# Experts 2 to 7: turning the normed tokens with a DRAM trip and VectorE's 32x32 blocks in place of TensorE's transposes

## The chip, the cores and the metric

The kernel runs on one core of one Trainium2 chip. The metric is the device time of one execution in microseconds (us). Before the change three runs took 626.05, 626.16 and 626.88 us, so the median is 626.16 us. This kernel's times can be told apart from about 0.2% on.

## The reference, cut to what matters

Two layers stand one behind the other on x of 4 x 1024 x 256 floats. The first is a gated attention layer (four batches of 1024 tokens); the change doesn't touch it. The second is a feed-forward layer of eight experts. Expert e gets 512 tokens (256 of each micro-batch) and its own weights:

```
x_attn = layernorm(x_hat) * g + b  ->  @ attn_w + attn_b + x_hat      # x_hat = layernorm(x)
h = gelu(x_attn @ w1[e] + b1[e])                                      # 256 -> 1024
y = h @ w2[e] + b2[e]                                                 # 1024 -> 256
o = gelu(y @ next_w + next_b)                                         # 256 -> 256
x = x + layernorm(o)
```

Layernorms run over the 256 features of a token. The matrix products contract over features, so the normed tokens, which come with tokens on the partitions, must be turned until features lie on the partitions. Every product is made of three matmuls (high times low, low times high, high times high part), so each operand is split in a `_hi` and a `_lo` tile: ScalarE (ACT) writes `_hi`, VectorE (DVE) or GpSimd (POOL) subtracts to get `_lo`.

## The kernel before, in words

Each engine has its own program, written out by hand; an engine works strictly in the order of its program and waits on semaphores, so the order in the code is the order on the chip. The expert programs are `expert(e, first, last, ahead)`, once for each engine: e = 0, 1, 6 and 7 are unrolled, e = 2 to 5 are a loop. `ahead` holds for e up to 5.

One expert on TensorE (PE): its loop over f = 0 to 7 makes `up(e, f)` (128 columns of h, 6 matmuls of 512 columns) and, two steps later, `down(e, f - 2)` (6 matmuls). At f = 2 stands the product of the expert before with next_w (`next_layer(e - 1)`, 24 matmuls of 256 columns, which waits for both halves of `y_low`, L1498). At f = 3, behind `down(e, 1)`, stand the eight 128x128 transposes of the next expert's normed tokens (`turn(e + 1, 0)` and `turn(e + 1, 1)`, L1874). At f = 7 stands `attn(e + 1)` (12 matmuls). Then `down_last(e, 0)`, `down_last(e, 1)` and `up(e + 1, 0)` close the expert.

What the next experts need is made beside that, one expert or two ahead:

- `xstats(e + 2)` (DVE, f = 5, L1450 and L1454): mean and variance of the 512 tokens in `xf`.
- `factors(e + 2)` (POOL, L675 to L689): nine small instructions; the one at L686 writes `e6` and raises `e4_ready`, the last writes `ratio`.
- `store_ratio`, `load_ratio` (SP's queue): the 512 ratios go to DRAM and come back on all partitions as `ratio_row`.
- `inner(e + 1)` (ACT, f = 2, L996): four instructions that norm `xf` into `l5`, tokens on partitions. So `inner` stands one expert behind its factors.
- `turned(e + 1, k)` (ACT, f = 3, behind `gelu_out(e - 1)`, L1010 and L1011): reads the turned tile, applies gain and shift, writes `l5_hi` and `l5T`, four instructions.
- `l5_low(e + 1, k)` and `x4_turned(e + 1, k)` (DVE, f = 3, L1467 and L1474): the low part, and the turned tile times `ratio_row` into `xa`. At f = 2 DVE stand `h_low(e, 2)`, `w1_low(e, 3)` and two `next_bias` (L1504); at f = 3 `h_low(e, 3)`, `gstats(e - 1)` (L1511, L1515) and then these.
- After `attn(e + 1)`: `xa_sum` (DVE, L1482), `xa_high` (ACT, L1017), `xa_low` (DVE).
- The end of the expert: ACT makes `y_high(e, 0)`, `w1_high(e + 1, 1)`, `y_high(e, 1)` (L1035, L1047); DVE makes `y_low(e, 0)`, `w1_low(e + 1, 1)`, `y_low(e, 1)` (L1498, L1521).

Within a step f, ACT makes `hidden(e, f)` (two gelus, L1025 `h_hi` and L1026 `h`) and DVE `h_low(e, f)` (L1493). `up(f)` uses the bank that `hidden(f - 2)` read, `down(f)` waits for `h_low(f)`.

SP issues all transfers of this part from one queue, in order: ratio load, tokens of e + 2, w1 and w2 of e + 1, residual of e - 1, ratio store of e + 2, result of e - 1.

Of the kernel before, what the change touches and what calls it, by code (L numbers as in the profile page):

```python
# [20 lines left out]
f32 = mybir.dt.float32  # L21
# [8 lines left out]
KE = E // P  # L30
S = 128
L = 128
HALF = 512
NH = T // HALF
TT = T // P
# [39 lines left out]
def program(nc, x, uvw, ow, w, cols, vbias, obias, cos, sin, w1, w2, aw, nw, b1, b2, nbias, out):  # L75
    bias_rows = nc.dram_tensor("bias_rows", [P, EXT], f32, kind="Internal").ap()
    x2 = nc.dram_tensor("x2_dram", [B * T, H], f32, kind="Internal").ap()
    ratios = nc.dram_tensor("ratios", [HALF], f32, kind="Internal").ap()
    ctx = ExitStack()
    with ctx:  # L80
        def sb(name, shape, dt=f32):
# [97 lines left out]
        def turn_bank(e, k):  # L179

            return M[k]

        def attn_bank(e, d):

            return M[d] if is_first(e) else M[KH + d]
# [26 lines left out]
                      (tk[:, :], tks[:, :]))  # L212

        last_order = (0, 1, 3, 2)

        x_v = x.rearrange("(b t p) d -> b p t d", b=B, p=P)
        xh_v = x.rearrange("(b h t p) d -> b h p t d", b=B, h=NH, p=P)
# [84 lines left out]
        x2_ready = sem("x2_ready")  # L302


        xe_v = x2.rearrange("(m e t p) d -> m e p t d", m=2, e=NX, p=P)
        out_v = out.rearrange("(m e t p) d -> m e p t d", m=2, e=NX, p=P)
        ratios_v = ratios.rearrange("(p t) -> p t", t=TH)
# [25 lines left out]
        ratio_stored = sem("ratio_stored")  # L333
        ratio_loaded = sem("ratio_loaded")
        l5_ready = sem("l5_ready")
        etr_done = sem("etr_done")
        x4T_ready = sem("x4T_ready")
        l5_staged = sem("l5_staged")
# [31 lines left out]
        def _(sp):  # L370
# [47 lines left out]
            def load_ratio(e):  # L418
                wait_apart(sp, (x0_loaded, 16), (ratio_stored, 16 * (e + 1)), (x4T_ready, 2 * e))
                sp.dma_start(ratio_row[:, :], ratios.partition_broadcast(P)).then_inc(ratio_loaded, 16)  # L420

            def load_w1(e):
                sp.wait_ge(w1_ready, NQ * e)
                sp.dma_start(w1_raw[:, :, :], w1_v[e]).then_inc(w1_loaded, 16)
# [46 lines left out]
            load_w2(1)  # L471
            store_ratio(2)
            store_half(1)
            load_ratio(2)
            load_x(3)
            load_w1(2)
            load_w2(2)
            load_residual(0)
            store_ratio(3)
            store(0)  # L480
            sp.wait_ge(x2_stored, 32 * B)
            with sp.Fori(2, NX - 2) as e:
                load_ratio(e + 1)
                load_x(e + 2)
                load_w1(e + 1)
                load_w2(e + 1)
                load_residual(e - 1)
                store_ratio(e + 2)
                store(e - 1)
            load_ratio(NX - 1)  # L490
            load_w1(NX - 1)
            load_w2(NX - 1)
            load_residual(NX - 3)
# [275 lines left out]
        def _(act):  # L769
# [219 lines left out]
            def inner(e):  # L989

                act.wait_ge(e4_ready, e + 1)
                act.wait_ge(etr_done, 2 * e)
                if is_first(e):
                    act.wait_ge(x1_ready, TT * B)
                for t in range(TH):
                    last = nc.scalar.activation(l5[:, t, :], xf[:, t, :], ACT.Identity, bias=e6[:, t, :],  # L996
                                                scale=e4[:, t, :])
                last.then_inc(l5_ready, 1)

            def turned(e, k):  # L1000

                act.wait_ge(etr_done, 2 * e + k + 1)
                act.wait_ge(attn_done, 2 * e)
                act.wait_ge(l5T_ready, 2 * e)
                if is_first(e):
                    act.wait_ge(v_ready, TT * B)
                    act.wait_ge(q_ready, 2 * B)
                    act.wait_ge(k_ready, 2 * B)
                gain, shift = col[:, C_FG + k:C_FG + k + 1], col[:, C_FB + k:C_FB + k + 1]
                nc.scalar.activation(l5_hi[:, k, :], turn_bank(e, k)[:, :], ACT.Identity, bias=shift, scale=gain)  # L1010
                nc.scalar.activation(l5T[:, k, :], turn_bank(e, k)[:, :], ACT.Identity, bias=shift, scale=gain  # L1011
                                     ).then_inc(l5_staged, 1)

            def xa_high(e, d):
# [39 lines left out]
            def expert(e, first, last, ahead):  # L1054


                for f in range(KF):
                    hidden(e, f)
                    if f == 0 and first:
                        o_high(B - 1, 1, KE - 1)  # L1060
                    if f == 0 and not first:
                        w2_high(e, 1)
                    if f == 1 and first:
                        act.wait_ge(kv_done, 16 * B)
                        w2_high(e, 0)
                        w2_high(e, 1)
                    if f == 1:
                        if not first:
                            w1_high(e, 2)
                        w2_high(e, 2)  # L1070
                        if not first:
                            w1_high(e, 3)
                    if f == 2:
                        if not last:
                            inner(e + 1)
                        w2_high(e, 3)
                    if f == 3 and first:
# [12 lines left out]
                    if f == 6 and not last:  # L1090
                        w1_high(e + 1, 0)
                if not last:
                    w2_high(e + 1, 0)
                    xa_high(e + 1, 0)
                    xa_high(e + 1, 1)
                y_high(e, 0)
                if not last:
                    w1_high(e + 1, 1)
                    y_high(e, 1)
# [53 lines left out]
        def _(dve):  # L1153
# [303 lines left out]
            def gnorm(e):  # L1457
# [4 lines left out]
                                                   ALU.subtract, ALU.mult)  # L1462
                last.then_inc(gn_ready, 1)

            def l5_low(e, k):
                dve.wait_ge(l5_staged, 2 * e + k + 1)
                nc.vector.tensor_tensor(l5_lo[:, k, :], l5T[:, k, :], l5_hi[:, k, :].bitcast(f32),  # L1467
                                        ALU.subtract).then_inc(l5T_ready, 1)

            def x4_turned(e, k):  # L1470

                dve.wait_ge(l5_staged, 2 * e + k + 1)
                dve.wait_ge(ratio_loaded, 16 * (e + 1))
                nc.vector.tensor_tensor(xa[:, k, :].rearrange("d (t p) -> d t p", p=P),  # L1474
                                        turn_bank(e, k)[:, :].rearrange("d (t p) -> d t p", p=P),
                                        ratio_row[:, :].rearrange("d (p t) -> d t p", t=TH), ALU.mult
                                        ).then_inc(x4T_ready, 1)

# [45 lines left out]
            def expert(e, first, last, ahead):  # L1524
                for f in range(KF):
# [13 lines left out]
                    if f == 2 and not first:  # L1539
                        w1_low(e, 3)  # L1540
                        dve.wait_ge(out_ready, e - 1)
                        next_bias(e - 1, 0)
                        next_bias(e - 1, 1)
                    if f == 4 and first:
                        last_anorm(1)
                        dve.wait_ge(small_hi, 2)
                        nc.vector.tensor_tensor(nw_lo[:, :, :], nw_raw[:, :, :], nw_hi[:, :, :].bitcast(f32),
                                                ALU.subtract).then_inc(small_split, 1)

                        dve.wait_ge(nb_hi_ready, 1)  # L1550
                        dve.wait_ge(acc_read, 8 * B)
                        nc.vector.scalar_tensor_tensor(nb_pair[:, :], nb_hi[:, :].bitcast(f32), ident[0:2, 1:2],
                                                       nb_row[0:2, 0, :], ALU.mult, ALU.subtract
                                                       ).then_inc(nb_split, 1)
                    if f == 3 and not first:
                        gstats(e - 1)
                    if f == 3 and not last:
                        l5_low(e + 1, 0)
                        l5_low(e + 1, 1)
                        x4_turned(e + 1, 0)  # L1560
                        x4_turned(e + 1, 1)
                    if f == 5 and ahead:
# [97 lines left out]
        def _(pe):  # L1660
# [296 lines left out]
            def expert(e, first, last, ahead):  # L1957
                if first:
                    up(e, 0)
                for f in range(KF):  # L1960
# [12 lines left out]
                        projection(B - 1, 1, 1)  # L1973
                    if f >= 2:
                        down(e, f - 2)
                    if f == 3 and not last:
                        if first:
                            pe.wait_ge(a_ready, 4 * B)
                        turn(e + 1, 0)
                        turn(e + 1, 1)  # L1980
                if last:
# [93 lines left out]
```

## Time and profile before

| what | value |
|---|---|
| profiled execution | 626.17 us, its span 624.4 us |
| PE | 610.2 us, 98% of the span |
| DVE, ACT, POOL | 478.9, 385.1, 298.6 us |
| chain that ended last | PE 77%, ACT 9%, issue 5%, DVE 4%, POOL 4% |
| one issue of a DMA on SP (ratio, tokens, weights) | 0.34 to 0.48 us |
| store of 512 KB (`x_dram<-xres`), issue to landing | 3.0 us |

The span is the time from the first to the last instruction that the profiler saw; 1.77 us of the execution lie around it. A timeline row gives start, duration, engine, line, operation, output and inputs, and in brackets the idle time ahead of the instruction with what ended it. Durations overlap: the next instruction of an engine starts before the one in front has ended, so a queue's pace is read from start to start (the 512-column matmuls last 0.39 us and start every 0.23 us).

### The profile page before, as it was taken

The page shows a single profiled execution, that of the slowest core. Times are in us where ns is not written, and L with a number is a line of the kernel's source. Part 1 is how long each engine was busy: PE and PEld are TensorE (multiplying, and loading weights), DVE is VectorE, ACT ScalarE, POOL GpSimd, SP SyncE. Part 2 cuts the span into 40 slices and gives each one's busy share as a digit, 9 for nine tenths or more (in the row PEclk, how much of TensorE's full clock was granted, in tenths as well). Part 3 has the DMA queues.
Part 4 walks back from the last instruction along what each step waited for, and adds up shares of the span by engine and source line. Part 5 has one row for each costly group of instructions (what it writes and reads, how often), then busy time and mean ns, then how long its engine had stood idle before and what let it go on. Part 6 is the DMA issues. An engine that isn't in the chain of part 4 may idle for free.

```text
span 624.4 us, 9657 instructions
## 1 busy us (share of the span) xinstructions
PE 610.2 (98%) x3008; PEld 510.4 (82%) x3008; DVE 478.9 (77%) x900; ACT 385.1 (62%) x669; POOL 298.6 (48%) x355
## 2 busy tenths in 40 slices
PE   7999999999999999999999999999999999999995
PEld 7877888878888878888878888888878787878884
DVE  6879957878857878867978778887686858586765
ACT  4883617582717582717585325678687776869663
POOL 4871904874204874114874020763736455464331
PEclk9999999999999999999999999999999999999998
DMA  8203002003002013002015205336261625346303
GB/s 269 58 1 102 2 0 69 1 34 102 1 1 69 1 35 101 0 0 67 0 35 167 52 2 167 104 102 196 74 203 51 202 65 187 104 149 192 95 1 101
DMA packets 42178, 49.32 MB, mean 79 GB/s; under 512 B 3360, under 2 KB 37920, under 8 KB 42144
## 3 DMA queue, kind: packets, MB, share of 16 engines
q1 hardware_dynamic: 41440, 47.97, 24.3%
q10 hardware_dynamic: 704, 0.93, 0.5%
q8 instruction: 17, 0.28, 0.2%
q14 instruction: 17, 0.14, 0.1%
HBM read 40.10 MB, written 8.80 MB: 78 GB/s over the span
## 4 chain that ended last, share of the span: by engine, by line
PE 77%; ACT 9%; issue 5%; DVE 4%; POOL 4%; DMA 1%; ACTq 0%; DVEq 0%; SPq 0%; POOLq 0%
PE A L59 15%; PE A L61 15%; PE A L60 15%; PE W L59 10%; PE W L61 10%; PE W L60 10%; ACT l L996 2%; ACT l5T L1011 2%; DVE xa L1474 1%; ACT l_hi L1010 1%; ACT h L1026 1%; PE W L1668 1%; DMA xin<-in_x 1%; ACT g L1041 1%; DVE h_lo L1493 1%
## 5 line engine op out<-in xcount | busy, mean ns | idle before, releaser
L853 ACT ACTIVATE kn_hi<-W 128x512 fp32r<-128x512 f32 x64 | 38.1, 596 | 110.1 <-DVE W L1316 110.1
L59 PE MATMUL A<-kn_hi,v_lo 128*128 128x512 f32 x256 | 99.9, 390 | 0.0
L61 PE MATMUL A<-kn_hi,v_hi 128*128 128x512 f32 x256 | 99.7, 390 | 0.0
L60 PE MATMUL A<-kn_lo,v_hi 128*128 128x512 f32 x256 | 99.7, 390 | 0.0
L1493 DVE TENSOR_TENSOR h_lo<-h,h_hi 128x512 fp32r<-128x512 f32 x64 | 47.0, 743 | 40.9 <-ACT h L1026 40.9
L1025 ACT ACTIVATE h_hi<-A,b1c 128x512 fp32r<-128x512 f32 x64 | 44.3, 692 | 38.4 <-PE A L61 31.6
L1311 DVE SCALAR_TENSOR_TENSOR kt<-W,bias 128x512 f32<-128x512 f32 x64 | 43.9, 685 | 31.5 <-PE W L61 31.2
L707 POOL TENSOR_TENSOR w_lo<-w_raw,w_hi 128x512 fp32r<-128x512 f32 x32 | 46.0, 1442 | 40.2 <-ACT w_hi L1052 40.2
L1302 DVE TENSOR_TENSOR kn_lo<-W,kn_hi 128x512 fp32r<-128x512 f32 x64 | 43.8, 685 | 17.5 <-ACT kn_hi L853 16.4
L59 PEld LDWEIGHTS A<-kn_hi,v_lo 128*128 128x128 f32 x256 | 48.0, 188 | 10.8 <-issue 0.6
L61 PEld LDWEIGHTS A<-kn_hi,v_hi 128*128 128x128 f32 x256 | 48.1, 188 | 10.2
L60 PEld LDWEIGHTS A<-kn_lo,v_hi 128*128 128x128 f32 x256 | 48.0, 188 | 10.1
L59 PE MATMUL A<-h_hi,w_lo 128*128 128x512 f32 x128 | 50.4, 394 | 2.1 <-DVE h_lo L1493 2.1
L59 PE MATMUL A<-xa_hi,w_lo 128*128 128x512 f32 x128 | 50.6, 396 | 0.1
L60 PE MATMUL A<-xa_lo,w_hi 128*128 128x512 f32 x128 | 49.9, 390 | 0.0
L61 PE MATMUL A<-xa_hi,w_hi 128*128 128x512 f32 x128 | 49.9, 390 | 0.0
L61 PE MATMUL A<-h_hi,w_hi 128*128 128x512 f32 x128 | 49.9, 390 | 0.0
L60 PE MATMUL A<-h_lo,w_hi 128*128 128x512 f32 x128 | 49.8, 389 | 0.0
L1316 DVE SCALAR_TENSOR_TENSOR W<-kt 128x512 f32<-128x512 f32 x64 | 46.9, 733 | 0.2
L612 POOL TENSOR_TENSOR ave<-amv,eps 128x4 f32<-128x4 f32 x8 | 4.8, 603 | 84.0 <-DVE amv L1252 84.0
L1026 ACT ACTIVATE h<-A,b1c 128x512 f32<-128x512 f32 x64 | 44.2, 691 | 0.0
L59 PE MATMUL W<-ow_hi,o_lo 128*128 128x256 f32 x128 | 36.0, 281 | 0.0
(238 smaller groups left out, 1723.2 us busy)
## 6 DMA issues: line engine op xcount, KB each, us to landing
w_raw<-in_w SPq DMA_DIRECT2D x16, 1024.0 KB, 7.6
xres<-in_x SPq DMA_DIRECT2D x8, 512.0 KB, 3.5
x_dram<-xres SPq DMA_DIRECT2D x8, 512.0 KB, 3.0
xf<-x_dram SPq DMA_DIRECT2D x16, 256.0 KB, 3.0
xr<-x_dram SPq DMA_DIRECT2D x16, 256.0 KB, 9.3
out<-xr SPq DMA_DIRECT2D x14, 256.0 KB, 2.5
xin<-in_x SPq DMA_DIRECT2D x3, 1024.0 KB, 5.9
ratio_row<-ratios SPq DMA_DIRECT2D x8, 256.0 KB, 3.7
```

The lines of the kernel that those rows point to most:

```text
L59: nc.tensor.matmul(out, w_lo, x_hi, start=start, stop=False)
L60: nc.tensor.matmul(out, w_hi, x_lo, start=False, stop=False)
L61: return nc.tensor.matmul(out, w_hi, x_hi, start=False, stop=stop)
L707: nc.gpsimd.tensor_tensor(w2_lo[:, ks, :], w2_raw[:, ks, :], w2_hi[:, ks, :].bitcast(f32), ALU.subtract).then_inc(w2_ready, 1)
L853: nc.scalar.activation(kn_hi[:, n % KR, :], W[n % 2][:, :], ACT.Copy).then_inc(kn_hi_ready, 1)
L996: last = nc.scalar.activation(l5[:, t, :], xf[:, t, :], ACT.Identity, bias=e6[:, t, :], scale=e4[:, t, :])
L1025: nc.scalar.activation(h_hi[:, f % HR, :], HB[f % 2][:, :], ACT.Gelu, bias=b)
L1026: nc.scalar.activation(h32[:, f % 2, :], HB[f % 2][:, :], ACT.Gelu, bias=b).then_inc(h_staged, 1)
L1302: nc.vector.tensor_tensor(kn_lo[:, n % KR, :], W[n % 2][:, :], kn_hi[:, n % KR, :].bitcast(f32), ALU.subtract).then_inc(kn_ready, 1)
L1311: nc.vector.scalar_tensor_tensor(kt[:, n % 2, :], W[n % 2][:, :], S ** -0.5, bias[:, c0:c0 + HALF], ALU.mult, ALU.add).then_inc(t_ready, 1)
L1316: nc.vector.scalar_tensor_tensor(W[n % 2][:, :], kt[:, n % 2, :], 0.0, kt[:, n % 2, :], ALU.max, ALU.mult).then_inc(kn_staged, 1)
L1493: nc.vector.tensor_tensor(h_lo[:, f % HR, :], h32[:, f % 2, :], h_hi[:, f % HR, :].bitcast(f32), ALU.subtract).then_inc(h_ready, 1)
```

## The change

For experts 2 to 7 (`by_blocks`) the eight transposes on TensorE go. Instead:

1. `inner(e + 2)` stands at the end of `expert(e)` on ACT, behind `xa_high(e + 1, 1)` and ahead of `y_high(e, 0)`, for e = 0 to 5; at f = 2 it is left only in expert 0, for expert 1. It writes `l5` with its columns grouped in another order.
2. SP stores `l5` (512 KB) to a DRAM tensor `inners` (`store_l5`) and loads it back (`load_l5`) by four DMAs, one for each 32 partitions, in pieces of 64 floats (256 B), 2048 of them, so that a 32x32 block is left to turn in place.
3. DVE turns these blocks at f = 2 behind `next_bias` (`turn_blocks(e + 1, 0)`, `turn_blocks(e + 1, 1)`, two instructions of 128x512), into `xa`.
4. `turned` (ACT) and `x4_turned` (DVE) read `xa` in SBUF, not a PSUM bank, and `x4_turned` stands at f = 4 behind `h_low(e, 4)`, not at f = 3.

```diff
+        def turned_tile(e, k):
+            return xa[:, k, :] if by_blocks(e) else turn_bank(e, k)[:, :]
+        def grouped(tile):
+            return tile.rearrange("p (j k c) -> p k j c", j=NQD, k=KH)
+        def plain(tile):
+            return tile.rearrange("p (k j c) -> p k j c", j=NQD, k=KH)
+        def blocks(tensor, k):
+            return tensor[:, :, :].rearrange("p t (i k c) -> p (t i) k c", k=KH, c=Q)[:, :, k, :]
+        inners_v = inners.rearrange("(t p) d -> p t d", p=P)
+        inners_q = inners.rearrange("(m r) (j c) -> j r m c", r=Q, j=NQD)
...
+            def store_l5(e):
+                wait_apart(sp, (x0_loaded, 16), (l5_ready, e + 1))
+                sp.dma_start(inners_v, l5[:, :, :]).then_inc(l5_stored, 16)
+            def load_l5(e):
+                wait_apart(sp, (x0_loaded, 16), (l5_stored, 16 * (e - 1)))
+                for j in range(NQD):
+                    sp.dma_start(l5[Q * j:Q * (j + 1), :, :].rearrange("r t (i c) -> r (t i) c", c=2 * Q),
+                                 inners_q[j]).then_inc(l5_loaded, 16)
...
             with sp.Fori(2, NX - 2) as e:
                 load_ratio(e + 1)
+                load_l5(e + 1)
                 load_x(e + 2)
                 load_w1(e + 1)
                 load_w2(e + 1)
                 load_residual(e - 1)
                 store_ratio(e + 2)
+                store_l5(e + 2)
                 store(e - 1)
...
             def inner(e):
                 act.wait_ge(e4_ready, e + 1)
-                act.wait_ge(etr_done, 2 * e)
+                if by_blocks(e) and not (isinstance(e, int) and e == 2):
+                    act.wait_ge(l5_turned, 2 * e - 4)
+                else:
+                    act.wait_ge(etr_done, 2 * e)
...
                     if f == 2:
-                        if not last:
+                        if first:
                             inner(e + 1)
                         w2_high(e, 3)
...
                     xa_high(e + 1, 0)
                     xa_high(e + 1, 1)
+                if ahead:
+                    inner(e + 2)
                 y_high(e, 0)
...
+            def turn_blocks(e, k):
+                dve.wait_ge(l5_loaded, 16 * NQD * (e - 1))
+                dve.wait_ge(xa_ready, 2 * e)
+                nc.vector.transpose(xa[:, k, :].rearrange("p (m r) -> p m r", r=Q), blocks(l5, k)
+                                    ).then_inc(l5_turned, 1)
...
                         next_bias(e - 1, 0)
                         next_bias(e - 1, 1)
+                        if not last:
+                            turn_blocks(e + 1, 0)
+                            turn_blocks(e + 1, 1)
...
                     if f == 3 and not last:
                         l5_low(e + 1, 0)
                         l5_low(e + 1, 1)
+                    if f == (3 if first else 4) and not last:
                         x4_turned(e + 1, 0)
                         x4_turned(e + 1, 1)
...
-                    if f == 3 and not last:
-                        if first:
-                            pe.wait_ge(a_ready, 4 * B)
+                    if f == 3 and first:
+                        pe.wait_ge(a_ready, 4 * B)
                         turn(e + 1, 0)
                         turn(e + 1, 1)
```

## Rows read from the trace of the kernel before

**Rows 1.** Windows, expert 3: length, then busy (and count) PE, PEld, DVE, ACT, POOL, PEclk, DMA, GB/s:

```profile
476.02:504.97 28.95, 28.56 (x141) 23.90 (x140) 21.02 (x44) 22.15 (x39) 14.82 (x16) 1.00 0.44 136
```

**Rows 2.** Waits of PE from 370 us on: total, times, longest:

```profile
PE A L59 <- DVE h_lo L1493: 2.1, 6, 0.4
```

**Rows 3.** Timeline of PE in expert 3:

```profile
482.77 0.39 PE L61 MATMUL A<-xa_hi,w_hi 128*128 128x512 f32 x1
...
484.36 1.03 PE L1874 MATMUL W<-ident,l 128*128 128x128 f32 x8
485.15 0.48 PE L59 MATMUL A<-xa_hi,w_lo 128*128 128x512 f32 x1
...
491.84 0.39 PE L61 MATMUL A<-xa_hi,w_hi 128*128 128x512 f32 x1
492.62 0.47 PE L59 MATMUL A<-h_hi,w_lo 128*128 128x512 f32 x1 [0.39 <-DVE h_lo L1493]
```

**Rows 4.** Timeline of ACT in expert 3:

```profile
481.73 2.07 ACT L996 ACTIVATE l<-xf,e 128x256 f32<-128x256 f32 x4
483.70 0.62 ACT L1052 ACTIVATE w_hi<-w_raw 128x512 fp32r<-128x512 f32 x1
484.22 0.67 ACT L1025 ACTIVATE h_hi<-A,b1c 128x512 fp32r<-128x512 f32 x1
...
486.40 0.78 ACT L1010 ACTIVATE l_hi<-W,col 128x512 fp32r<-128x512 f32 x1
...
489.62 0.72 ACT L1026 ACTIVATE h<-A,b1c 128x512 f32<-128x512 f32 x1
...
501.26 0.69 ACT L1035 ACTIVATE y_hi<-A,b2c 128x512 fp32r<-128x512 f32 x1 [1.34 <-PE A L61]
```

**Rows 5.** Timeline of DVE in expert 3:

```profile
483.08 1.28 DVE L1504 TENSOR_TENSOR g<-W,nb_row 128x512 f32<-128x512 f32 x2
...
486.54 1.41 DVE L1511 BATCH_NORM_STATS2 graw<-g 128x6 f32<-128x256 f32 x4 [0.32 <-ACT g L1041]
...
488.35 0.66 DVE L1467 TENSOR_TENSOR l_lo<-l5T,l_hi 128x512 fp32r<-128x512 f32 x1
...
489.83 2.04 DVE L1474 TENSOR_TENSOR xa<-W,ratio_row 128x512 f32<-128x512 f32 x2
491.76 1.31 DVE L1493 TENSOR_TENSOR h_lo<-h,h_hi 128x512 fp32r<-128x512 f32 x2
492.97 1.42 DVE L1450 BATCH_NORM_STATS2 xraw<-xf 128x6 f32<-128x256 f32 x4
...
503.54 0.74 DVE L1498 SCALAR_TENSOR_TENSOR y_lo<-A,b2c,y_hi 128x512 fp32r<-128x512 f32 x1
```

**Rows 6.** Timeline of POOL in expert 3, the instruction that writes e6:

```profile
499.54 0.38 POOL L686 TENSOR_TENSOR e<-e 128x4 f32<-128x4 f32 x1
```

**Rows 7.** Groups by line on ACT, a copy from PSUM and one from SBUF:

```profile
L853 ACT ACTIVATE kn_hi<-W 128x512 fp32r<-128x512 f32 x64 | 38.1, 596 | 110.1 <-DVE W L1316 110.1
...
L1052 ACT ACTIVATE w_hi<-w_raw 128x512 fp32r<-128x512 f32 x21 | 13.3, 632 | 0.0
```

**Rows 8.** Timeline at the end of expert 0, four engines:

```profile
414.47 0.69 ACT L1035 ACTIVATE y_hi<-A,b2c 128x512 fp32r<-128x512 f32 x1 [0.63 <-PE A L61]
...
414.71 0.20 POOL L686 TENSOR_TENSOR e<-e 128x4 f32<-128x4 f32 x1
...
416.55 0.75 DVE L1498 SCALAR_TENSOR_TENSOR y_lo<-A,b2c,y_hi 128x512 fp32r<-128x512 f32 x1
...
418.27 0.28 PE L59 MATMUL W<-nw_hi,y_lo 128*128 128x256 f32 x1
```

**Rows 9.** DMA queue: packets, MB, share of 16 engines; 471.5 to 474.0 us, then whole span:

```profile
q1 hardware_dynamic: 144, 0.00, 3.1%
...
q1 hardware_dynamic: 41440, 47.97, 24.3%
...
x_dram<-xres SPq DMA_DIRECT2D x8, 512.0 KB, 3.0
```

More of the change, by code:

```diff
@@ L32 @@
 L = 128
+Q = 32
+NQD = P // Q
 HALF = 512
@@ L78, in program @@
     ratios = nc.dram_tensor("ratios", [HALF], f32, kind="Internal").ap()
+    inners = nc.dram_tensor("inners_dram", [HALF, H], f32, kind="Internal").ap()
     ctx = ExitStack()
@@ L181, in turn_bank, with by_blocks @@
             return M[k]
+        def by_blocks(e):
+            return not (isinstance(e, int) and e < 2)
+        def turned_tile(e, k):
+            return xa[:, k, :] if by_blocks(e) else turn_bank(e, k)[:, :]
         def attn_bank(e, d):
@@ L335, in program @@
         l5_ready = sem("l5_ready")
+        l5_stored = sem("l5_stored")
+        l5_loaded = sem("l5_loaded")
+        l5_turned = sem("l5_turned")
         etr_done = sem("etr_done")
@@ L473, in _ @@
             store_half(1)
+            store_l5(2)
             load_ratio(2)
+            load_l5(2)
             load_x(3)
@@ L479, in _ @@
             store_ratio(3)
+            store_l5(3)
             store(0)
@@ L488, in _ @@
                 store_ratio(e + 2)
+                store_l5(e + 2)
                 store(e - 1)
             load_ratio(NX - 1)
+            load_l5(NX - 1)
             load_w1(NX - 1)
@@ L995, in inner @@
                 for t in range(TH):
-                    last = nc.scalar.activation(l5[:, t, :], xf[:, t, :], ACT.Identity, bias=e6[:, t, :],
-                                                scale=e4[:, t, :])
+                    into, source = l5[:, t, :], xf[:, t, :]
+                    if by_blocks(e):
+                        into, source = grouped(into), plain(source)
+                    last = nc.scalar.activation(into, source, ACT.Identity, bias=e6[:, t, :], scale=e4[:, t, :])
                 last.then_inc(l5_ready, 1)
             def turned(e, k):
-                act.wait_ge(etr_done, 2 * e + k + 1)
+                if by_blocks(e):
+                    act.wait_ge(l5_turned, 2 * e + k - 3)
+                else:
+                    act.wait_ge(etr_done, 2 * e + k + 1)
                 act.wait_ge(attn_done, 2 * e)
@@ L1009, in turned @@
                 gain, shift = col[:, C_FG + k:C_FG + k + 1], col[:, C_FB + k:C_FB + k + 1]
-                nc.scalar.activation(l5_hi[:, k, :], turn_bank(e, k)[:, :], ACT.Identity, bias=shift, scale=gain)
-                nc.scalar.activation(l5T[:, k, :], turn_bank(e, k)[:, :], ACT.Identity, bias=shift, scale=gain
+                nc.scalar.activation(l5_hi[:, k, :], turned_tile(e, k), ACT.Identity, bias=shift, scale=gain)
+                nc.scalar.activation(l5T[:, k, :], turned_tile(e, k), ACT.Identity, bias=shift, scale=gain
                                      ).then_inc(l5_staged, 1)
@@ L1474, in x4_turned @@
                 nc.vector.tensor_tensor(xa[:, k, :].rearrange("d (t p) -> d t p", p=P),
-                                        turn_bank(e, k)[:, :].rearrange("d (t p) -> d t p", p=P),
+                                        turned_tile(e, k).rearrange("d (t p) -> d t p", p=P),
                                         ratio_row[:, :].rearrange("d (p t) -> d t p", t=TH), ALU.mult
```

## The prediction, made before the changed kernel was built or run

> **What bounds the kernel now.** I read the windows of one expert first, then PE's waits, then the timelines of the engines over the same expert. The window from one `next_layer` to the next is 28.95 us long and PE is busy in 28.56 of them [rows 1]: TensorE sets the pace of the experts. PE's only waits there are six for `h_lo`, 0.4 us each at most [rows 2]. So time goes only where PE's queue gets shorter, and only as long as no other engine's queue becomes longer than what is left. That second clause is what I look at most, since the change puts work on ACT, DVE and SP ahead of instructions that PE waits for. All instants below are of expert 3; experts 1 to 5 have the same program.
>
> **What goes on PE.** The eight transposes start at 484.36 and the next matmul at 485.15; that one lasts 0.48 where 0.39 is usual [rows 3]: 0.79 + 0.09 = 0.88 us. The wait for `h_lo` at 492.62 costs 492.62 - 491.84 - 0.23 = 0.55 us [rows 3]. It comes about because `h_low(4)` stands on DVE behind `x4_turned`; the change puts it ahead, so I count it as gone. PE's own queue is shorter by 1.43 us in each of experts 1 to 6 (the transposes turned in expert e are those of e + 1).
>
> **What is added, and the chain that it makes.** `inner(e + 2)` now stands on ACT ahead of `y_high(e, 0)`, and it waits for `e6` of the same expert. Behind it on ACT are `y_high(0)`, `w1_high`, `y_high(1)` and the next `hidden(0)`; behind `y_high` on DVE are `y_low(0)`, `w1_low`, `y_low(1)`; and for the last of these PE waits in `next_layer`. So a ring closes through all engines: `next_layer`, `up(2)`, `hidden(2)`, `h_low(2)`, `next_bias`, the DVE queue as far as `xstats`, POOL's factors, `inner`, `y_high`, `y_low`, `next_layer`. I follow it with the durations of before.
>
> (a) Up to `next_bias`: unchanged. It starts 483.08; two at 0.60 from start to start, so DVE is free for the next instruction at 484.28 [rows 5].
> (b) ACT without `inner` at f = 2: `hidden(3)` started at 484.22 behind it, and `up(3)`'s last matmul ends at 482.77 + 0.39 = 483.16 [rows 3, 4]. With 0.1 for the semaphore, `hidden(3)`, `gelu_out`, `turned` and `hidden(4)` come 0.95 us earlier. `turned` reads SBUF now. A copy of 128x512 takes 596 ns from PSUM and 632 from SBUF [rows 7], so I add 0.036 to each of four: 0.15. The ends for one `turned` instruction are 0.52 (a copy from SBUF, start to start 483.70 to 484.22) and 0.68: four old `turned` and one `h_hi` took 486.40 to 489.62, 0.64 each [rows 4], and 0.036. I take the upper, as the instruction with gain and shift is the same one as before. `h` of step 4 ended at 489.62 + 0.72 = 490.34 [rows 4]; now 490.34 - 0.95 + 0.15 = 489.54.
> (c) DVE: two `turn_blocks` of d each, `h_low(3)` 0.61, `gstats` 1.81 (486.54 to 488.35), two `l5_low` of 0.61 [rows 5]: free for `h_low(4)` at 484.28 + 2d + 3.64 = 487.92 + 2d. No row shows a transpose on DVE. The nearest is `h_low`, also 128x512 floats with runs side by side: (492.97 - 491.76) / 2 = 0.61 start to start; the dearest of that shape is `x4_turned` with a strided operand, (491.76 - 489.83) / 2 = 0.97, or 1.06 alone [rows 5]. I take 0.61. Then DVE is free at 489.14, ahead of ACT's 489.54; d costs nothing up to 0.81.
> (d) `h_low(4)` at 489.54, 0.61; two `x4_turned` 1.93 (the stride is that of `ratio_row`, which stays); `h_low(5)` 0.60; `xstats` at 492.68, where it was at 492.97 [rows 5]. The ring gains 0.29 here.
> (e) POOL's factors and `e6` follow `xstats` as before: 499.54 + 0.38 = 499.92 [rows 6], now 499.63. DVE's queue of before frees `xa_high(1)` by then, so `e6` comes last.
> (f) `inner`: four in 1.97 (481.73 to 483.70) [rows 4], so from 499.67 to 501.64. `y_high(0)` stood at 501.26 [rows 4]: 0.38 later, though everything ahead of it is earlier.
> (g) `y_low(1)` ended at 503.54 + 0.74 = 504.28 [rows 5]; now 504.66. PE needs 0.17 from there (492.45 to 492.62 at the `h_lo` wait) and 0.09 to restart: `next_layer` at 504.92.
>
> PE alone would be there at 504.97 - 1.43 = 503.54, so it idles some 1.3 us in front of `next_layer`; the period is 28.90 in place of 28.95. PE's saving is eaten by a wait for POOL and ACT.
>
> **Expert 0** has the added `inner` and no transposes less. `e6` is there at 414.91, `inner` runs to 416.92, `y_high(0)` moves from 414.47 by 2.45; `y_low(1)` ended at 417.30 and PE came at 418.27, so 0.97 - 0.17 = 0.80 are slack [rows 8]: 1.65 + 0.09 = 1.74 us lost. **Expert 6** makes no statistics and no `inner`, so its `y_high` is in time and PE's 1.43 stay gained.
>
> **The DRAM trip.** `inner` done at 501.64, store 0.4 + 3.0 (as the 512 KB of `x_dram<-xres` [rows 9]), four issues from 505.1 to 506.7. Packets of 256 B are not in the trace alone. From below: 144 packets of the ratio store filled 3.1% of 16 engines in 2.5 us, 8.6 ns each; from above: 41440 packets of some 1.2 KB took 24.3% of 624.4 us, 58.6 ns each [rows 9]. 2048 packets on 16 engines are then 1.1 or 7.5 us, landing at 507.5 or 513.9; `turn_blocks` wants them at 484.28 + 28.90 = 513.2. I take a quarter of the upper price, by the bytes, and it is hidden by 4 us. SP's other work behind it comes no later: tokens and weights no longer wait for an `inner` at f = 2, and the result of e - 1 waits for POOL longer than for `l5`. Behind a late `turn_blocks` would stand `h_low(3)` and the whole ring.
>
> **Sum against the profiled 626.17:** +1.74 (expert 0) - 5 x 0.05 (experts 1 to 5) - 1.43 (expert 6) = +0.06, so 626.2; the median shown is 626.16, the same. About 0.2% (1.25 us) is what a measurement of this kernel can tell from no change. The likeliest's own range is 624.9 to 627.4.
>
> **Rivals.**
> 1. *PE's gain comes through.* Six times 1.43 and nothing lost: 617.6. `inner` would have to be done before `y_high(0)` is due, 2 us earlier than POOL lets it. For it: PE is the busy engine. Against it: (e) and [rows 8]. 0.05.
> 2. *The ring is shorter.* With `turned` at 0.52, ACT is ready at 489.54 - 4 x 0.16 = 488.90 and DVE binds at 489.14: 0.40 x 5 = 2.0 us off, 624.2. For it: ACT's plain copies run at that pace. Against: `turned` was slower than them before [rows 4]. 0.22.
> 3. *VectorE's turn is dear (slower).* At d = 0.97 `h_low(4)` starts at 489.86, at 1.06 at 490.04: 0.32 or 0.50 x 5 = 1.6 or 2.5 us, 627.8 to 628.7; it decides from d = 0.81 on. For it: strided reads cost that on `x4_turned`. Against: the blocks' rows are 32 floats side by side. 0.18, small additions of the same side (ACT's grouped writes) included.
> The Trainium skill's page "VectorE: DVE Perf Modes", section "The three transpose paths", gives VectorE 311 ns for a 128x128 bf16 turn in 32x32 blocks. Taken per 128 columns that is 1.24 us for one `turn_blocks`, an estimate, and the ring would lose 0.86 x 5: 630.5. Taken as one start and then one column per cycle, it would be some 0.71 us, and 626.2 stands. No row here tells which.
> 4. *The load is late (slower).* At 58.6 ns a packet DVE waits 0.7 us in each of experts 2 to 6, and in expert 1, where the store stands behind the last attention half on SP, some 2.9: 632.6. 0.10.
> The same skill's page "DMA: Bandwidth & Descriptors", section "Specifications", asks for 512 B and more for line rate, which speaks for this rival; no row here has 256 B pieces alone.
>
> **How the numbers follow.** Likeliest (no change that can be told) 0.45; rivals 1 and 2, faster, 0.05 + 0.22; rivals 3 and 4, slower, 0.18 + 0.10. Faster 0.27, same 0.45, slower 0.28. The range goes down past rival 2 to 622.8 and up past rival 3 to 630.2; it leaves out rival 1 and most of 4, and some tails.
>
> **What would show it.** PE's waits list `y_lo` (L1498 of before) in front of the 256-column matmuls, some 1.7 us once and 1.3 us five times, and no `h_lo`; ACT's `l` is released by POOL's `e` and `y_hi` follows it without a gap; 16 transposes on PE in place of 64; `turn_blocks` shows its d and follows `next_bias` without a wait for DMA; the window of expert 3 is as long as before with PE less busy. It is wrong if PE runs through `next_layer` (rival 1), if DVE idles on `l5` (rival 4), or if `h_low(4)` waits for DVE's queue and not for ACT (rival 3).

## The result, and the profile after

The changed kernel takes 634.37 us (median of four executions, 633.45 to 635.17), the kernel before 626.4 beside it: a ratio of 1.013 with a 95% interval of 1.0118 to 1.0142. The change makes the kernel 1.3% slower; 626.2 was forecast, with a range to 630.2.

The window of expert 3 comes first, from one `next_layer` to the next (columns as in [rows 1], which it answers):

```profile
482.31:512.40 30.09, 28.14 (x132) 22.87 (x132) 25.10 (x47) 22.46 (x39) 14.99 (x17) 1.00 0.61 165
```

It is 1.14 us longer than before although PE is busy 0.42 us less: for 1.95 us of the window PE stands still. DVE has become busier by 4.08 us. The two turns account for 1.3 of that; where the rest is from is the main finding below.

PE's waits from 370 us on (total, times, longest; they answer [rows 2]):

```profile
PE W L61 <- DVE y_lo L1559: 10.6, 6, 2.2
PE A L61 <- ACT h L1078: 1.8, 6, 0.3
```

The wait for `h_lo` has gone, and one for `y_lo` stands in its place, 2.2 us in expert 0 and some 1.7 in each of five others (a new one for `h` costs 0.3 in each of six). The wait for `y_lo` is the one that the prediction's ring leads to. The ring's last links in expert 3, POOL's and ACT's timelines (they answer [rows 6] and [rows 4]):

```profile
506.38 0.38 POOL L730 TENSOR_TENSOR e<-e 128x4 f32<-128x4 f32 x1
...
506.87 2.08 ACT L1046 ACTIVATE l<-xf,e 128x256 f32<-128x256 f32 x4
508.86 0.67 ACT L1087 ACTIVATE y_hi<-A,b2c 128x512 fp32r<-128x512 f32 x1
```

`inner` starts 0.11 us after `e6` has ended and `y_high` follows without a gap. So the ring is closed as foreseen, but it is longer. Where, DVE's timeline of the same window tells (answering [rows 5]):

```profile
484.48 1.81 DVE L1582 TENSOR_TENSOR w_lo<-w_raw,w_hi 128x512 fp32r<-128x512 f32 x1
488.27 0.69 DVE L1554 TENSOR_TENSOR h_lo<-h,h_hi 128x512 fp32r<-128x512 f32 x1 [1.98 <-ACT h L1078]
488.88 1.78 DVE L1582 TENSOR_TENSOR w_lo<-w_raw,w_hi 128x512 fp32r<-128x512 f32 x1
490.58 1.28 DVE L1565 TENSOR_TENSOR g<-W,nb_row 128x512 f32<-128x512 f32 x2
491.78 1.29 DVE L1523 STREAM_TRANSPOSE xa<-l 128x512 f32<-128x512 f32 x2
493.00 0.64 DVE L1554 TENSOR_TENSOR h_lo<-h,h_hi 128x512 fp32r<-128x512 f32 x1
...
496.63 0.69 DVE L1554 TENSOR_TENSOR h_lo<-h,h_hi 128x512 fp32r<-128x512 f32 x1
...
499.82 1.40 DVE L1504 BATCH_NORM_STATS2 xraw<-xf 128x6 f32<-128x256 f32 x4
...
510.34 1.35 DVE L1582 TENSOR_TENSOR w_lo<-w_raw,w_hi 128x512 fp32r<-128x512 f32 x1
511.61 0.74 DVE L1559 SCALAR_TENSOR_TENSOR y_lo<-A,b2c,y_hi 128x512 fp32r<-128x512 f32 x1
```

`w1_low` (`w_lo`) takes 1.78 us at 488.88, which is `w1_low(3)`, and 1.35 at 510.34, which is `w1_low(1)` of the next expert. In the kernel before the same two took 0.68 and 0.86. `w1_low(2)` at 484.48 is as long (1.81 for 0.68) but costs nothing here, as DVE has to wait 1.98 us behind it anyway. The neighbours on POOL in the changed kernel:

```profile
488.83 1.28 POOL L751 TENSOR_TENSOR w_lo<-w_raw,w_hi 128x512 fp32r<-128x512 f32 x1 [3.09 <-ACT w_hi L1104]
...
509.86 1.28 POOL L751 TENSOR_TENSOR w_lo<-w_raw,w_hi 128x512 fp32r<-128x512 f32 x1
```

Both times POOL's `w2_low` (also `w_lo`) is running. It ends at 490.11, and DVE's ends at 490.66, 0.55 later: about what `w1_low` takes from start to start when alone (0.60). It looks as if DVE had stood until POOL was done; the first experiment tests it. The kernel before, expert 3: `w1_low(3)`, POOL's `w2_low(3)` and `w1_low(1)`:

```profile
482.48 0.68 DVE L1521 TENSOR_TENSOR w_lo<-w_raw,w_hi 128x512 fp32r<-128x512 f32 x1
...
484.40 1.28 POOL L707 TENSOR_TENSOR w_lo<-w_raw,w_hi 128x512 fp32r<-128x512 f32 x1 [3.83 <-ACT w_hi L1052]
...
502.76 0.86 DVE L1521 TENSOR_TENSOR w_lo<-w_raw,w_hi 128x512 fp32r<-128x512 f32 x1
```

There the first two were 1.9 us apart, because ACT's `w2_high(3)`, for which POOL waits, stood behind `inner` at f = 2. The change took `inner` away from there, `w2_high(3)` came 2 us forward, and so did `w2_low(3)`, onto `w1_low(3)`.

`next_layer` starts at 420.68, 452.19, 482.31, 512.40, 542.51, 572.61 and 600.68 us, before at 418.27, 447.08, 476.02, 504.97, 533.91, 562.84 and 591.69. From start to start the experts take 9.0 us more in this execution: expert 0 +2.41, expert 1 +2.70, experts 2 to 5 +4.66 together, expert 6 -0.78.

Expert 1 has a second cause. Windows of the changed kernel (the last three columns are the granted clock, the DMA share and GB/s):

```profile
421.00:422.00 1.00, 1.00 (x11) 1.00 (x10) 1.00 (x1) 1.00 (x3) 0.78 (x1) 1.00 1.03 328
422.00:423.00 1.00, 1.00 (x8) 1.00 (x7) 1.00 (x3) 1.00 (x3) 0.31 (x1) 0.53 1.07 219
423.00:424.00 1.00, 1.00 (x6) 1.00 (x6) 1.00 (x1) 0.13 (x1) 1.00 (x1) 0.50 0.48 141
424.00:425.00 1.00, 1.00 (x7) 1.00 (x6) 0.62 (x1) 0.00 (x0) 0.07 (x1) 0.50 0.66 154
```

After the 2.18 us in which PE stood in front of 420.68, its granted clock falls to the lower level (0.50 of full speed, 1.2 GHz) for some 3 us. Expert 1 is 1.4 us longer than experts 2 to 5 (31.51 against 30.1). It seems not to be in every execution: spans of 633.4 and 633.3 us come with a mean clock of 0.995 and 0.994, spans of 631.7 and 631.9 with 0.996 and 0.997; only the first of the four has a trace.

### The profile page after: what moved, and what is told of

It reads as the page before. It is cut to its first block, busy times and chain, and to the rows that moved or that the text cites. A ratio compares the mean times of both kernels' runs of the same rounds, so it can differ in the third digit from the quotient of the medians.

```text
span 633.4 us, 9639 instructions
## 1 busy us (share of the span) xinstructions
PE 609.1 (96%) x2960; PEld 506.1 (80%) x2960; DVE 501.2 (79%) x912; ACT 387.2 (61%) x669; POOL 299.8 (47%) x355
## 4 chain that ended last, share of the span: by engine, by line
PE 59%; DVE 15%; issue 8%; POOL 8%; ACT 6%; DMA 2%; DVEq 1%; SPq 0%; ACTq 0%; POOLq 0%
PE A L61 12%; PE A L63 11%; PE A L62 11%; PE W L61 8%; PE W L63 8%; PE W L62 8%; DVE xa L1535 2%; POOL e L727 2%; DVE w_lo L1582 1%; ACT l L1046 1%; DVE xraw L1504 1%; POOL e L728 1%; DVE h_lo L1554 1%; DVE g L1565 1%; DVE xa L1523 1%
## 5 line engine op out<-in xcount | busy, mean ns | idle before, releaser
L1554 DVE TENSOR_TENSOR h_lo<-h,h_hi 128x512 fp32r<-128x512 f32 x64 | 50.6, 793 | 25.4 <-ACT h L1078 25.3
L1582 DVE TENSOR_TENSOR w_lo<-w_raw,w_hi 128x512 fp32r<-128x512 f32 x32 | 38.5, 1203 | 0.0
```

Source lines behind the costliest of these rows:

```text
L1554: nc.vector.tensor_tensor(h_lo[:, f % HR, :], h32[:, f % 2, :], h_hi[:, f % HR, :].bitcast(f32), ALU.subtract).then_inc(h_ready, 1)
L1582: nc.vector.tensor_tensor(w1_lo[:, :, ns], w1_raw[:, :, ns], w1_hi[:, :, ns].bitcast(f32), ALU.subtract).then_inc(w1_ready, 1)
```

## The experiments

Theory 1: the ring is closed by the place of `inner`, and `w1_low` meeting `w2_low` makes it longer than PE's queue of before. Theory 2: the place of `inner` alone is the cause. Theory 3: the DRAM trip or the turn on DVE costs the time. Theory 4, put up for a later run: DVE is slow there whatever instruction it runs, beside POOL or by the DMA traffic.

**The meeting taken away** (kernel after, on POOL):

```diff
             def w2_low(e, q):
                 pool.wait_ge(w2_hi_ready, NQ * e + q + 1)
+                if q == 3 and not is_first(e):
+                    pool.wait_ge(w1_ready, NQ * e + 4)
+                if q == 0 and not is_first(e):
+                    pool.wait_ge(w1_ready, NQ * e + 2)
```

> The kernel after, with POOL's w2_low(e, 3) held back until DVE has made w1_low(e+1, 3), and POOL's w2_low(e, 0) held back until DVE has made w1_low(e, 1) (e from 1 on), so that the two never run at the same moment. Theory 1 (the ring of waits is closed, and it is longer than forecast because w1_low on DVE takes 1.3 to 1.8 us beside POOL's w2_low in place of 0.7): w1_low falls back to 0.7 us, the period from next_layer to next_layer from 30.1 to 28.8 to 29.1 us, the stall in expert 0 under 2 us, and the time to 625 to 628 us. Theory 2 (the place of inner alone makes the ring so long, POOL's work has no part): no change, 633 to 635. Theory 3 (the 256-byte load and its traffic slow DVE or TensorE): no change, 633 to 635.

Measured: 625.43 us, ratio to the kernel before 0.9991 (0.9982 to 1.0001). Expert 3, the window and the two rows of DVE that were long:

```profile
476.94:505.71 28.77, 27.82 (x132) 22.98 (x132) 22.79 (x46) 22.17 (x40) 15.56 (x17) 1.00 0.64 173
```

```profile
483.50 0.68 DVE L1586 TENSOR_TENSOR w_lo<-w_raw,w_hi 128x512 fp32r<-128x512 f32 x1
...
504.31 0.68 DVE L1586 TENSOR_TENSOR w_lo<-w_raw,w_hi 128x512 fp32r<-128x512 f32 x1
```

Two waits on POOL take off 8.9 us. Theories 2 and 3 expected nothing of it. `w1_low(3)` starts as far behind `next_layer` as in the changed kernel (6.56 us, 6.57 there) and under as much DMA traffic (173 GB/s in the window, 165 there); only POOL has been moved away, and it is short again. So DMA traffic isn't what made it long. PE still waits for `y_lo` six times, 6.0 us in all: the ring is still closed, at 28.77 us, and still eats PE's saving.

**Only the first of the two waits** (the `q == 3` lines alone):

> The kernel after, with only POOL's w2_low(e, 3) held back until DVE has made w1_low(e+1, 3); w2_low(e, 0) is as in the change. Of the 9 us that the first of these runs took off, theory 1 gives 1.1 us to each of experts 1 to 6 by w1_low(3), so the time is 626.5 to 629.5 us: the 0.5 us by w1_low(1) and the slow clock after the stall in expert 0 stay. If w1_low(1) and the clock were the larger part: 631 to 634 us.

Measured: 629.88 us, ratio 1.0066 (1.0049 to 1.0082), just outside what was expected. The period is 29.45, so `w1_low(3)` is worth 0.65 us per expert and not 1.1, and the other wait 0.68, more than the 0.5 given to it. Two windows of this kernel behind the stall in expert 0:

```profile
422.00:423.00 1.00, 1.00 (x10) 1.00 (x9) 1.00 (x3) 1.00 (x3) 0.37 (x1) 1.00 0.91 216
423.00:424.00 1.00, 1.00 (x9) 0.96 (x8) 1.00 (x1) 0.07 (x1) 1.00 (x1) 1.00 0.44 135
```

The stall there is as long (2.18 us) and the granted clock stays at 1.00. That the slow clock would stay, as was expected, did not hold in this execution.

**The place of `inner` alone** (kernel before, ACT only; transposes stay on TensorE, no trip, no turn on DVE):

```diff
                     if f == 2:
-                        if not last:
+                        if first:
                             inner(e + 1)
                         w2_high(e, 3)
...
+                if ahead:
+                    inner(e + 2)
                 y_high(e, 0)
```

> The kernel before, with one edit: inner(e+2) stands at the end of expert e ahead of y_high(e, 0) in place of f = 2 of expert e+1. TensorE's transposes stay, no DRAM trip, no turn on VectorE. Theory 1: the same ring, and w2_high(3) and w2_low(3) come 2 us forward onto w1_low(3), so 630 to 635 us, w1_low(3) at 1.3 us or more. Theory 2 (place alone): 626 to 629, w1_low(3) at 0.7. Theory 3 (trip and turn): 625.5 to 627.

Measured: 630.21 us, ratio 1.0069 (1.0053 to 1.0086). `w1_low(3)` takes 1.78, PE waits for `y_lo` in six experts (4.5 us in all) and the period is 29.3. Half of the loss is there without trip and turn, so theory 3 falls as the whole cause; but 0.8 us per expert of the changed kernel (30.1 against 29.3) are not there.

**The place and the waits on POOL together** (the two edits above on the kernel before):

> The kernel before with inner(e+2) at the end of expert e ahead of y_high (TensorE's transposes stay, no trip, no turn on VectorE), and POOL's w2_low(e, 3) and w2_low(e, 0) held back until DVE has made w1_low(e+1, 3) and w1_low(e, 1). The closed ring without the meeting of DVE and POOL. Theory 1 (both are needed for a loss beyond expert 0): experts 1 to 6 at 28.8 to 28.95 us, only expert 0 pays for its added inner some 1.4 us, 626.5 to 628 us. Theory 2 (the place alone): as without the gates, 629.5 to 631.

Measured: 623.92 us, ratio 0.9969 (0.9958 to 0.9979): better than expected, and faster than before. Theory 2 falls: the place alone costs nothing once the meeting is gone, except in expert 0, the one place where PE still waits for `y_lo` (1.3 us). I had left out a gain: without `inner` at f = 2 ACT is early for `hidden(3)` and those behind it, and PE's wait for `h_lo` [rows 2] goes, 28.95 to 28.30:

```profile
476.92:505.22 28.30, 28.30 (x141) 23.94 (x141) 20.99 (x44) 22.31 (x39) 14.61 (x17) 1.00 0.43 139
```

With the trip and the turn as well (28.77, the first experiment) the period is 0.47 longer, although PE is busy 0.48 us less. `xstats`, which starts the way to `e6`, comes 16.07 us behind `next_layer` here and 16.85 there, where `x4_turned` stands behind `h_low(4)` and `turned` reads SBUF. DVE's time for the turns doesn't bind: `h_low(4)` waits 0.20 us for ACT there. Which of the trip, the turn and the new places costs the 0.47 no run separates. The experiment ahead of this one lacks all of them too, which fits its 29.3 against 30.1.

**The meeting alone** (kernel before, one swap on ACT):

```diff
                     if f == 2:
+                        w2_high(e, 3)
                         if not last:
                             inner(e + 1)
-                        w2_high(e, 3)
```

> The kernel before, with one edit on ScalarE: at f = 2 the fourth w2_high stands ahead of inner and not behind it. Nothing of the change is in it. POOL's w2_low(e, 3) then comes 2 us earlier, onto DVE's w1_low(e, 3). Theory 1 (the two operations of two SBUF inputs wait for one another): w1_low(3) 1.3 to 1.8 us in place of 0.68, DVE's queue to h_low(4), for which TensorE waits, is 1.1 us longer, so the period is 29.5 to 30.1 in place of 28.95 us and the time 629 to 633 us. Theory 2 (the place of inner ahead of y_high is the whole cause) and theory 3 (the trip and the turn): no change, 625.5 to 627 us.

Measured: 626.0 us, ratio 0.9997 (0.9988 to 1.0007): no change, against all that theory 1 expected of the time. Yet they do meet:

```profile
482.60 1.29 POOL L707 TENSOR_TENSOR w_lo<-w_raw,w_hi 128x512 fp32r<-128x512 f32 x1 [1.88 <-ACT w_hi L1052]
...
482.65 1.79 DVE L1521 TENSOR_TENSOR w_lo<-w_raw,w_hi 128x512 fp32r<-128x512 f32 x1
```

DVE lost only idle time: in the kernel before it waits 1.14 us for `hidden(3)` a little later, and here that wait is gone. So in the kernel before neither half of theory 1 costs by itself; the loss is the ring, without slack, and the meeting in it.

**Another instruction in the same place** (kernel after; the low part of w1 is left out):

```diff
-                nc.vector.tensor_tensor(w1_lo[:, :, ns], w1_raw[:, :, ns], w1_hi[:, :, ns].bitcast(f32),
-                                        ALU.subtract).then_inc(w1_ready, 1)
+                nc.vector.tensor_scalar(w1_lo[:, :, ns], w1_raw[:, :, ns], zero[:, 0, :], zero[:, 0, :],
+                                        ALU.subtract, ALU.mult).then_inc(w1_ready, 1)
```

> The kernel after, with w1_low on DVE as an operation of one SBUF input (the raw weight times zero; the low part of w1 is left out of the product). Nothing else is moved, POOL runs beside it as in the change. Theory 1 as a matter of two SBUF inputs: w1_low takes 0.5 to 0.8 us everywhere, and the time falls to 625 to 629 us. Theory 4 (DVE is slow there whatever it does, by POOL or by the DMA traffic): w1_low stays at 1.3 to 1.8 us, 632 to 635 us.

Measured: 635.53 us, ratio 1.0149 (1.0128 to 1.0169). With one tensor to read the instruction takes 0.54 us by itself and is held all the same:

```profile
487.79 1.28 POOL L751 TENSOR_TENSOR w_lo<-w_raw,w_hi 128x512 fp32r<-128x512 f32 x1 [2.55 <-ACT w_hi L1104]
...
487.84 1.52 DVE L1582 TENSOR_SCALAR w_lo<-w_raw,zero 128x512 fp32r<-128x512 f32 x1
```

So "two SBUF inputs" is too narrow a condition, and theory 4 had the instruction right; by the first experiment it is POOL and not the DMA traffic. The time says nothing more here: the shorter instruction moved the queue, PE waits for `xa_lo` instead (9.2 us in five waits), and behind three of these waits its granted clock falls to 0.50.

**`inner` moved behind `y_high`** (kernel after, ACT only):

```diff
-                if ahead:
-                    inner(e + 2)
                 y_high(e, 0)
                 if not last:
                     w1_high(e + 1, 1)
                     y_high(e, 1)
+                if ahead:
+                    inner(e + 2)
```

> The kernel after, with inner(e+2) moved on ACT from ahead of y_high(e, 0) to behind y_high(e, 1); all else stays, DRAM trip and VectorE turn too. Theory 1 and 2 (the ring through inner and y_high makes TensorE wait): TensorE's wait for y_lo goes, the period falls below 28.95 us, and the time is 617 to 625; the price is an l5 load that starts some 2 us later and hidden(0) of the next expert behind inner. Theory 3 (the trip itself, its DMAs or the turn on DVE): still 632 to 635.

Measured: 632.72 us, ratio 1.0106 (1.0089 to 1.0123). The forecast of theories 1 and 2 fell, and the time lies where theory 3 put it; what I called a price, the later load, is the new bound. PE's waits:

```profile
PE A L61 <- ACT h L1078: 7.8, 6, 1.4
PE W L61 <- DVE y_lo L1559: 2.2, 5, 0.5
```

The wait for `h` stands in front of `up(6)`, which uses the bank that `hidden(4)` read. Followed back in expert 3:

```profile
489.02 1.30 DVE L1523 STREAM_TRANSPOSE xa<-l 128x512 f32<-128x512 f32 x2 [1.18 <-DMA l<-inners_dram]
...
489.76 0.82 ACT L1062 ACTIVATE l_hi<-xa,col 128x512 fp32r<-128x512 f32 x1 [1.26 <-DVE xa L1523]
...
493.90 0.50 PE L61 MATMUL A<-xa_hi,w_lo 128*128 128x512 f32 x1 [1.29 <-ACT h L1078]
```

DVE's turn waits for the load of `l5` in all six experts, 0.8 to 1.4 us each, and `turned`, `hidden(4)` and PE wait behind it. With `inner` behind `y_high` the store is issued 0.37 us ahead of `next_layer` (477.92 and 478.29), in the changed kernel 3.39 us ahead (478.92 and 482.31). So here the trip itself costs time, by its length, which is the mechanism of the prediction's rival 4. `w1_low(3)` still meets POOL (1.78), and `w1_low(1)` takes 2.27 beside POOL's result, which leaves the wait for `y_lo`.

**The load in whole rows of 1 KB** (kernel after; the regrouping of the tokens is left out):

```diff
-                    sp.dma_start(l5[Q * j:Q * (j + 1), :, :].rearrange("r t (i c) -> r (t i) c", c=2 * Q),
-                                 inners_q[j]).then_inc(l5_loaded, 16)
+                    sp.dma_start(l5[:, j, :], inners_v[:, j, :]).then_inc(l5_loaded, 16)
```

> The kernel after, with the load of l5 in whole rows of 1 KB by four DMAs in place of 2048 pieces of 256 bytes; the blocks then lie in the wrong places, so the output leaves out the regrouping of the tokens. Theory 1 and 2: no change, 633 to 635.5. Theory 3 (small pieces are what costs): under 631.

Measured: 635.05 us, ratio 1.0132 (1.0115 to 1.0149). The pieces of 256 bytes cost this kernel nothing: DVE waits for no load with either. The load itself lands 3.8 us behind its issue (median) in place of 4.8, so this run doesn't tell what the pieces cost where DVE does wait for the load, as in the experiment ahead of this one.

**The ring opened.** The first experiment's kernel, with `e6` made 4 us earlier and `inner` put where ACT is free:

```diff
 # ACT, end of an expert
+                if ahead:
+                    inner(e + 2)
                 if not last:
-                    w2_high(e + 1, 0)
                     xa_high(e + 1, 0)
+                    w2_high(e + 1, 0)
                     xa_high(e + 1, 1)
-                if ahead:
-                    inner(e + 2)
                 y_high(e, 0)
 # DVE: l5_low from f = 3 to 5, x4_turned from 4 to 6, xstats from 5 to 3
-                    if f == 3 and not last:
+                    if f == (3 if first else 5) and not last:
                         l5_low(e + 1, 0)
                         l5_low(e + 1, 1)
-                    if f == (3 if first else 4) and not last:
+                    if f == 3 and ahead:
+                        xstats(e + 2)
+                    if f == (4 if first else 6) and not last:
                         x4_turned(e + 1, 0)
                         x4_turned(e + 1, 1)
-                    if f == 5 and ahead:
-                        xstats(e + 2)
 # POOL
+                    if not last:
+                        pool.wait_ge(w1_ready, NQ * e + NQ + 2)
                     result(e - 1)
```

In expert 0 DVE's `last_anorm(1)`, `nw_lo` and `nb_pair` go from f = 4 to 5; on SP `store(e - 2)` behind `load_x(e + 2)` takes the place of `store(e - 1)` at the loop's end.

> The first of these runs (both w2_low held back), and the ring opened: xstats(e+2) stands on DVE at f = 3 behind gstats (in expert 0 behind l5_low), l5_low at f = 5 and x4_turned at f = 6; inner(e+2) on ScalarE stands behind hidden(e, 7), ahead of xa_high; the result of e-1 on POOL waits for w1_low(e+1, 1) and its store is one expert later in SP's queue. If the ring is the whole loss and nothing new is late, e6 is there 4 us earlier, TensorE waits for nothing in next_layer, the period is 27.5 us and the time 617 to 620 us. If DVE's, POOL's or SP's queue is late in its place: 621 to 627 us. Theory 3 (the trip itself costs): over 627 us.

Measured: 618.76 us, ratio 0.9886 (0.9869 to 0.9902): 1.1% faster than the kernel before, as expected (the period is 0.2 us longer than the 27.5 of the expectation). Expert 3:

```profile
473.53:501.27 27.74, 27.74 (x133) 22.99 (x132) 23.82 (x46) 22.46 (x39) 15.72 (x17) 1.00 0.63 182
```

PE is busy in all of it; from 370 us on it waits once, 0.2 us, in the layer ahead. The trip and the turn thus do what they are there for, once `inner` is not in PE's way and the store starts early enough (DVE waits for no load here).

**The same without the two waits of `w2_low`:**

> The kernel with early factors and inner, without the two waits that hold w2_low(e, 3) and w2_low(e, 0) back, so that w2_low(e, 3) meets w1_low(e, 3) again. If the meeting costs only what the closed ring makes of it, as its free occurrence in the kernel before suggests: w1_low(3) at 1.3 to 1.8 us, but TensorE still without a wait of over 0.5 us and 618.5 to 621 us. If it costs by itself, 1.1 us to each of six experts: 624 to 626 us.

Measured: 621.81 us, ratio 0.9936 (0.9919 to 0.9952), between the two expectations. The period is 28.30 in place of 27.73: the meeting, 1.1 us on DVE, costs half of itself even where the ring has slack; PE waits for `h` six times, 0.3 us each.

## Why the prediction was wrong

Two terms of the ring were mis-sized, steps (a) and (g): `w1_low` on DVE, put in as unchanged, is held by POOL. Times in expert 3, from the start of its `next_layer`, forecast (the prediction's instants less 476.02) and measured (less 482.31):

| step | forecast | measured | later by |
|---|---|---|---|
| (a) `next_bias` | 7.06 | 8.27 | 1.21 |
| (b), (c) `h_low(4)` | 13.52 | 14.32 | 0.80 |
| (d) `xstats` | 16.66 | 17.51 | 0.85 |
| (e) `e6` ended | 23.61 | 24.45 | 0.84 |
| (f) `y_high(0)` | 25.62 | 26.55 | 0.93 |
| (g) `y_low(1)` ended | 28.64 | 30.04 | 1.40 |
| `next_layer` | 28.90 | 30.09 | 1.19 |

- **Step (a) failed.** "Up to `next_bias`: unchanged" was argued for the instructions in the ring alone. `w1_low(3)`, 0.60 from start to start, became 1.70; the other 0.11 of the 1.21 is PE's restart, whose first matmul takes 0.22 from start to start in place of 0.11. I had counted what ACT gains without `inner` at f = 2 for `hidden(3)` and those behind it, and not for `w2_high(3)`, which stands right behind `inner` in [rows 4] and sends off POOL's `w2_low(3)`.
- **(b), (c).** `turn_blocks` is d = 0.61, from (493.00 - 491.78) / 2, the value taken; rival 3 is out. Of the 1.21 us, 0.41 are absorbed by the slack that (c) gave DVE (489.54 - 489.14 = 0.40). `h_low(4)` starts at 496.63 straight behind DVE's queue, and ACT's `h` ended at 496.60: the two are level, as `gelu_out` on ACT now waits for `next_bias` and `turned` took 0.71 for 0.68.
- **(d) to (f)** held: 3.19 for 3.14, 6.94 for 6.95, 2.10 for 2.01.
- **Step (g) failed too:** 3.49 for 3.02 (504.66 - 501.64) as `w1_low(1)` beside POOL's `w2_low` takes 1.27 from start to start, 0.78 before. PE's restart took 0.05 for 0.26.
- **Expert 0:** 2.41 for 1.74, by the same meeting (`w1_low(1)` at 1.60 us); without it 1.39. **Expert 6:** -0.78 for -1.43, and -1.33 without it. **The clock** after the stall in expert 0 had no term. **PE's saving** was 1.33 in expert 6 without the meeting and 1.21 in expert 3 of the opened ring, for 1.43.
- **The DRAM trip** was sized too short as well, and it is luck that the result doesn't show it. The forecast had the load in 4 us before `turn_blocks` wants it. In the changed kernel DVE waits for no load, so rival 4 isn't what happened; but there `w1_low(3)` makes DVE late. In the first experiment's kernel, where it doesn't, the turn waits for the load in two of six experts, 0.29 and 0.16 us. Expert 3 of that kernel, the turn and `h_low(4)`:

```profile
485.54 1.31 DVE L1527 STREAM_TRANSPOSE xa<-l 128x512 f32<-128x512 f32 x2 [0.16 <-DMA l<-inners_dram]
...
490.61 0.69 DVE L1558 TENSOR_TENSOR h_lo<-h,h_hi 128x512 fp32r<-128x512 f32 x1 [0.20 <-ACT h L1082]
```

From the end of `inner` (474.16) to this turn it is 11.4 us; the prediction's instants leave 513.2 - 501.64 = 11.6. So there was next to no slack. The packets had been priced at a quarter of 7.5 us, and from issue to landing a load took 4.8 us (median, changed kernel). The wait of 0.16 costs nothing, as `h_low(4)` has to wait for ACT as well.
- **Rivals 1 and 2** needed a shorter ring. The condition that rival 1 names, `inner` done before `y_high(0)` is due, is met in the run with the ring opened: 618.76 us, 617.6 in the prediction.

With the meeting taken away the ring measured 28.77 for the 28.90 forecast, and the kernel 625.43 for 626.2. The closed ring, its links and the loss of PE's saving were as worked out; the size of two terms in it was not. The trace of before already held the price of the first. Expert 7 makes no `inner` at f = 2, so its ACT queue there is the changed one:

```profile
598.01 1.29 POOL L707 TENSOR_TENSOR w_lo<-w_raw,w_hi 128x512 fp32r<-128x512 f32 x1 [2.03 <-ACT w_hi L1052]
...
598.06 1.79 DVE L1521 TENSOR_TENSOR w_lo<-w_raw,w_hi 128x512 fp32r<-128x512 f32 x1
```

DVE's next instruction starts at 599.77, so it is 1.71 from start to start. With 1.70 in (a) and 1.27 in (g), which no row of before shows, the same working gives 28.90 + 1.10 - 0.40 + 0.49 = 30.09. That it hits to the hundredth is luck: the differences that this sum leaves out, PE's restart among them, are 0.25 us on either side.

## What to carry to other kernels

An instruction taken out of a queue moves everything behind it forward, also what serves another engine: follow each of those to the engine that it releases, and look at what it runs beside there. A stretch of the trace of before that lacks that instruction anyway (here the last expert) shows how that comes out. Before work is put ahead of an instruction on which the next round waits, count the whole ring back to itself; if it is as long as the pacing engine's queue, make the operand earlier first. A slack that the result doesn't contradict is not confirmed by it: here the late load was hidden behind another delay, and came out where that was taken away or the store came later.

## What the runs showed of the hardware

- DVE and POOL held one another up. A `w1_low` of 0.68 us that started 0.05 us after POOL's `w2_low` of 1.28 took 1.78 and ended 0.55 us after it; POOL's went from 1.28 to 1.75 where DVE's `h_low` was first (482.26 beside 482.17 in the changed kernel). Which of the two is held can change with a few hundredths of a microsecond: `w1_low(2)` took 1.81 in expert 3 (from 484.48, POOL's `w2_low` from 484.45 took 1.29) and 0.68 in expert 4 (from 514.58, POOL's from 514.56 took 1.84). A `y_low`, which reads one of its operands from PSUM, took 0.75 from 509.67 on, beside POOL's result (to 509.90) and `w2_low` (from 509.86), and wasn't held. The Trainium skill's page "GPSIMD Engine Reference", section "Specifications", says that the two engines' SBUF interfaces are shared, with contention for DVE instructions of two SBUF inputs or in a 2-port mode; the trace agrees for two inputs at 1.78 against 0.68. The `TENSOR_SCALAR` with one tensor operand was held as well (1.52 against 0.54); whether it ran in such a mode no run here tells.
- VectorE's turn of 128x512 floats in 32x32 blocks takes 0.61 us from start to start. From the 311 ns for a 128x128 bf16 turn on the Trainium skill's page "VectorE: DVE Perf Modes", section "The three transpose paths", the prediction worked out two estimates: 1.24 us taken per 128 columns, and some 0.71 taken as one start and a column per cycle. The measurement lies near the second and rules out the first.
- PE's granted clock fell to its lower level (0.50) after a stall of 2.18 us in the changed kernel's trace and stayed at 1.00 after the same stall in that of the first wait alone. Both come in one execution too: with the other instruction in place of `w1_low`, the clock fell after waits of 1.88, 1.90 and 1.88 us (ended at 476.94, 508.41 and 569.80) and stayed at 1.00 after one of 1.90 (ended at 539.89). The experts with a fall are 31.2 to 31.7 us long, the one with the 1.90 us and no fall 29.9. What decides between the two stays open.
